# A language-model block on one core: weight units staged over more slots, row maxima turned behind a key piece, feed-forward loads half a turn earlier

**Profile.** One profiled execution on the slowest core, in us unless ns is written; L12 is line 12 of the kernel. 1 busy time (PEld: TensorE's weight loads), 2 busy tenths in 40 slices (PEclk: granted clock), 3 DMA queues, 4 the chain that ended last, 5 costly groups with the idle time before them and its releaser, 6 DMA issues. The chain is left out here.

```text
span 986.7 us, 11863 instructions
## 1 busy us (share of the span) xinstructions
PE 798.6 (81%) x4245; PEld 466.4 (47%) x4245; DVE 668.2 (68%) x987; ACT 441.9 (45%) x623; POOL 469.9 (48%) x356
## 2 busy tenths in 40 slices
PE   3869996889688589789968988988928889888864
PEld 1445664455445345545644644644413445544431
DVE  5634745765585586567558468568543999999993
ACT  1212116416533642452553453452714677777753
POOL 5744013565292455536538258366011256555542
PEclk9575678889798879979969989989869899999996
DMA  5464115116213420620630420510901111120000
GB/s 135 141 153 154 33 45 124 47 55 151 74 54 82 107 66 18 163 79 13 149 99 11 111 75 12 127 29 31 365 21 64 43 62 47 53 65 22 22 22 32
DMA packets 59137, 77.91 MB, mean 79 GB/s; under 512 B 26525, under 2 KB 36919, under 8 KB 58951
## 3 DMA queue, kind: packets, MB, share of 16 engines
q1 hardware_dynamic: 52455, 58.67, 20.8%
q0 software_dynamic: 6624, 18.49, 7.4%
HBM read 34.78 MB, written 16.92 MB: 52 GB/s over the span
## 5 line engine op out<-in xcount | busy, mean ns | idle before, releaser
L391 POOL TENSOR_TENSOR attn_probs<-attn_probs 128x2048 f32<-128x2048 f32 (+3 forms) x70 | 228.9, 3270 | 181.2 <-PE attn_outT L778 109.9
L1055 DVE TENSOR_REDUCE attn_part_max<-attn_work 128x1 f32<-128x512 f32 (+3 forms) x384 | 192.9, 546 | 54.8 <-PE attn_work L740 28.1
L925 ACT ACTIVATE attn_probs<-attn_scoresT 128x1024 f32<-128x1024 f32 (+1 forms) x192 | 151.9, 811 | 137.2 <-PE attn_scoresT L824 86.7
L740 PE MATMUL attn_work<-attn_k_stack,attn_q_stack 96*128 96x512 f32 (+3 forms) x384 | 151.5, 456 | 11.2 <-DVE attn_part_max L1055 8.3
L716 PE MATMUL attn_work<-xT,attn_w 128*128 128x512 f32 x576 | 154.5, 423 | 0.0
L821 PE MATMUL attn_scoresT<-attn_q_stack,attn_k_stack 98*128 98x512 f32 (+3 forms) x384 | 137.7, 433 | 7.7 <-ACT attn_probs L925 5.6
L716 PEld LDWEIGHTS attn_work<-xT,attn_w 128*128 128x128 f32 x576 | 114.1, 204 | 32.7 <-issue 7.4
L740 PEld LDWEIGHTS attn_work<-attn_k_stack,attn_q_stack 96*128 96x128 f32 x384 | 81.8, 221 | 77.0 <-issue 40.5
L1425 PE MATMUL feed_gu<-late,feed_xT 128*128 128x352 bf16 x512 | 85.6, 322 | 24.3 <-DVE feed_gu_sb L1327 24.3
L778 PE MATMUL attn_outT<-attn_probs,attn_v 128*32 128x512 f32 (+3 forms) x768 | 88.9, 537 | 1.4 <-ACT attn_probs L925 1.1
L821 PEld LDWEIGHTS attn_scoresT<-attn_q_stack,attn_k_stack 98*128 98x128 f32 x384 | 78.3, 217 | 24.3 <-ACT attn_probs L925 14.2
(11 more groups left out here) (119 smaller groups left out, 1203.1 us busy)
## 6 DMA issues: line engine op xcount, KB each, us to landing
attn_q_stack<-attn_qk SPq DMA_DIRECT2D x96, 128.0 KB, 2.3
attn_k_stack<-attn_qk POOLq DMA_DIRECT2D x64, 128.0 KB, 4.7
w_rows<-in_L_attn_W_qkv_dram SPq DMA_DIRECT2D x8, 768.0 KB, 4.3
h_scratch<-attn_probs SPq DMA_DIRECT2D x16, 256.0 KB, 2.0
attn_k_stack<-attn_qk SPq DMA_DIRECT2D x32, 128.0 KB, 4.0
attnT_scratch<-attn_attnT SPq DMA_DIRECT2D x16, 256.0 KB, 2.4
xT<-attnT_scratch SPq DMA_DIRECT2D x16, 256.0 KB, 2.8
out_dram<-feed_y SPq DMA_DIRECT2D x16, 256.0 KB, 2.0
```

Of the source, the lines that this page charges most:

```text
L391: eng.tensor_tensor(sums_at(s), sums_at(s), probs[:, PROBS_SLOT[s], :, 0:nq], ALU.add).then_inc(probs_added, 1)
L740: mm = pe.matmul(bank[:, 0:nk], q_stack[u][0:3 * HD, h, t * P:(t + 1) * P], k_stack[u][0:3 * HD, h, k0:k0 + nk], start=True, stop=not diag ...
L925: act.activation(probs[:, PROBS_SLOT[s], hp * 2:hp * 2 + 2, 0:nq], scoresT[hp][:, :, 0:nq], ACT.Exp, scale=SM_SCALE).then_inc(probs_made, 1)
L1055: dve.tensor_reduce(part_max[:, k0 // C, h, t:t + 1], work[u][:, 0:nk], AX_X, ALU.max, negate=True).then_inc(work_free[u], 1)
```

**Starting point.**

- median of 3 runs: 989.04 us (988.2 to 990.2)
- profiled execution: 988.53 us, span 986.7 us
- TensorE matmul (PE) busy: 798.6 us, 81%
- VectorE (DVE) busy: 668.2 us, 68%
- GpSimd (POOL) busy: 469.9 us, 48%
- ScalarE (ACT) busy: 441.9 us, 45%
- mean granted TensorE clock: 0.872
- first and last copy of turned maxima: start at 132.6 and 686.0 us

**Computes.**

```python
h = weight[x] + 2.0 * (lora_A[x] @ lora_B)             # rank 16
qkv = layernorm(h) @ W_qkv.T                           # 16 heads of 32
att = softmax(causal(q @ k.T / sqrt(32)))
h = h + (att @ v) @ W_out.T

z = layernorm(h)                                       # the feed-forward part
scale = max(abs(z)) / (448 * 6)
zr = (z / scale)[:, up_idx]
sx = max(abs(zr), axis=1) / 448;  qx = fp8(zr / sx)
def linear(qx, sx, scale, W, idx):                     # W by rows
    Wr = W[:, idx];  ws = max(abs(Wr), axis=1) / 448
    return qx * sx @ (fp8(Wr / ws) * ws).T * scale
t = silu(linear(.., w_gate, up_idx)[:, down_idx]) * linear(.., w_up, up_idx)[:, down_idx]
h = h + linear(*quantize(t, down_idx), w_down, down_idx)
```

**Patch.** A unit's stages are placed by a new table, which has one column for turns that begin with a gate/up unit ("g") and one for those that begin with a down unit ("d"). Slots below 0 lie in the turn before, slots from 48 on in the turn after. The transposes of the turned maxima move from the last slot of a turn into slot -1 of the next, behind the first of the two pieces of the following turn's k product. The feed-forward loads ("feed" 0: weights, scales, attention output) are issued at slot 34 of the seventh turn instead of slot 0 of the eighth; the transposes of W_out ("o") move from slots 20 to 23 of the eighth turn to slots 4 to 7. The places at which the last rows of a turn are finished move by three or four slots on three engines. At the start TensorE waits for the fp32 identity only, and for the bf16 identity ahead of the first score product. The low-rank product of the embedding runs in fp32 before and after.

```diff
@@ -255,14 +255,14 @@
               for k0 in range(0, (t + 1) * P, C)]
     NSC = len(SCORES)
     SLOTS = 4
-    LAST_SLOT = NS * SLOTS - 1
-
-
-    UNITS, UNITS_OF, UNIT_COLS = [], [], 0
+
+
+    UNITS, UNITS_OF = [], []
     CUT = 6 * P
     PARTS = [(0, CUT), (CUT, I_FF)]
     pairs, downs = iter(range(NI)), iter(range(KC))
-    for plan in ("ggg", "ggg", "ggg", "dg", "dg", "d", "d"):
+    PLANS = ("ggg", "ggg", "ggg", "dg", "dg", "d", "d")
+    for plan in PLANS:
         first = len(UNITS)
         for kind in plan:
             if kind == "g":
@@ -273,9 +273,13 @@
         UNITS_OF.append(range(first, len(UNITS)))
     NU = len(UNITS)
     assert NU == NI + 2 * KC
-    UNIT_AT = [{"load": -18, "max": 2, "bar": 4, "round": 7, "turn": 10},
-               {"load": -16, "max": 3, "bar": 9, "round": 12, "turn": 15},
-               {"load": 9, "max": 11, "bar": 14, "round": 16, "turn": 18}]
+
+    UNIT_AT = {"g": [{"load": -14, "max": 3, "bar": 8, "round": 11, "turn": 20},
+                     {"load": 4, "max": 9, "bar": 13, "round": 17, "turn": 28},
+                     {"load": 13, "max": 18, "bar": 20, "round": 50, "turn": 58}],
+               "d": [{"load": -14, "max": 3, "bar": 9, "round": 12, "turn": 20},
+                     {"load": 4, "max": 8, "bar": 14, "round": 17, "turn": 28},
+                     {"load": 13, "max": 18, "bar": 20, "round": 50, "turn": 58}]}
 
     def unit_width(k):
 
@@ -329,7 +333,7 @@
         half, ahead = ORDER[i + 1], i + 1
         if ahead < TURNS:
             if i >= 0:
-                half[-1] += [(ahead, "k", c) for c in range(NC)]
+                half[-1] = [(ahead, "k", 0)] + half[-1] + [(ahead, "k", c) for c in range(1, NC)]
                 for slot, c in zip(Q_SLOTS, range(NC)):
                     half[slot].append((ahead, "q", c))
             for slot, (kind, c) in zip(V_SLOTS, [(kind, c) for kind in ("v", "vt") for c in range(NC)]):
@@ -342,19 +346,19 @@
                     half[W_SLOT + c].append((None, "xh", c))
             for n in range(NSC):
                 half[FIRST_SCORES + n * (NS * SLOTS - 2 - FIRST_SCORES) // NSC].append((ahead, "s", n))
-            half[LAST_SLOT] += [(ahead, "m", a) for a in range(2)]
+            ORDER[i + 2][-1] += [(ahead, "m", a) for a in range(2)]
         else:
-            half[0].append((None, "feed", 0))
             for r in range(KC):
-                half[20 + r].append((None, "o", r))
-            half[30].append((None, "feed", 1))
+                half[4 + r].append((None, "o", r))
+            half[12].append((None, "feed", 1))
         if 0 <= i < len(UNITS_OF):
-            for k, at in zip(UNITS_OF[i], UNIT_AT):
+            for k, at in zip(UNITS_OF[i], UNIT_AT[PLANS[i][0]]):
                 for stage, slot in at.items():
-                    place = half if slot >= 0 else ORDER[i]
-                    place[slot if slot >= 0 else slot - 1].append((None, "u" + stage, k))
+                    place, slot = divmod(slot, NS * SLOTS)
+                    ORDER[i + 1 + place][slot].append((None, "u" + stage, k))
             if i == len(UNITS_OF) - 1:
-                half[UNIT_AT[1]["turn"] + 2].append((None, "z", 0))
+                half[12].append((None, "z", 0))
+                half[34].append((None, "feed", 0))
 
     for i in range(-1, TURNS):
         plan_half(i)
@@ -564,7 +568,7 @@
         load_w(0)
         sp.dma_start(didx[:, :], down_idx.rearrange("(t p) -> p t", p=P), allow_slow_non_contiguous=True
                      ).then_inc(didx_in, 16)
-        turns(prepare, attend_slot, finish, 10)
+        turns(prepare, attend_slot, finish, 13)
         sp.wait_ge(feed_in, 16 * (2 + 5 + LOADS + 1))
         for c in range(NC):
             sp.wait_ge(attn_stored[c], 16 * TURNS)
@@ -663,7 +667,7 @@
                            fill=MASKED, base=0, pattern=[[1, P]], channel_multiplier=-1
                            ).then_inc(masks_made, 1)
         pool.wait_ge(half_made, 2)
-        turns(prepare, attend_slot, finish, 8)
+        turns(prepare, attend_slot, finish, 11)
 
     @block.tensor
     def _(pe):
@@ -733,6 +737,7 @@
                 u = i % 2
                 if c == 0:
                     if i == 0:
+                        pe.wait_ge(ident_made, 3)
                         pe.wait_ge(masks_made, 6)
                     for k in range(3):
                         pe.wait_ge(stack_in[u][k], stacked(i, k))
@@ -825,8 +830,8 @@
                                    start=False, stop=True)
             mm.then_inc(scoresT_made, 1)
 
+        pe.wait_ge(ident_made, 2)
         pe.wait_ge(lb_in, 16)
-        pe.wait_ge(ident_made, 3)
         turns(prepare, attend_slot, finish, 0)
 
     @block.scalar
@@ -1058,7 +1063,7 @@
 
                     freed(dve, *(NUMBER[i, "s", c - k] for k in range(NB)))
                     if i >= 1:
-                        dve.wait_ge(work_made, NUMBER[i, "k", 0])
+                        dve.wait_ge(work_made, NUMBER[i - 1, "m", 1] + 1)
                     dve.tensor_tensor(neg_max[:, :, :], part_max[:, 0, :, :], part_max[:, 1, :, :],
                                       ALU.min).then_inc(neg_max_made, 1)
                     dve.wait_ge(neg_max_made, i * 3 + 1)
@@ -1096,7 +1101,7 @@
 
         for u in range(2):
             dve.memset(k_stack[u][3 * HD:3 * HD + 2, :, :].bitcast(F32), 1.0).then_inc(ones_made, 1)
-        turns(prepare, attend_slot, finish, 0)
+        turns(prepare, attend_slot, finish, 4)
 
 
 def feed(nc, ctx, identb, feed_weights, woT, attn_in, h_in, h_dram, attnT_dram, out):
```

**Effect.** New time over old: 0.974, so faster.

The changed kernel takes 963.0 us (median of 4 runs, 961.2 to 964.7) against 988.9 us, a ratio of 0.974 with a 95% interval of 0.971 to 0.976. It is 26 us faster. The forecast was 906 us, with a range from 876 to 944 us.

The account below looks back on a forecast made before the run. The prediction took TensorE and what stops it to bound the eight attention turns. From 989 us it took 48 (transposes), 13 (maxima), 25 (clock) and 5 (start), and added 8 for new waits: 906 us, between 876 and 944.

Parts of the forecast that it names:

- What bounds the kernel: Through the eight attention turns: TensorE, running in order, and what stops it, longest at the weight-unit transposes waiting for VectorE's rounding.
- 48 us of time for the waits at the transposes: Weight-unit transposes in the turns: later slots give the rounding about 15 us of lead, removing 48 of 56.6 us.
- 8 us for new waits: Added against the gain: about 8 us of new waits on GpSimd's additions and on the third unit's load.
- The clock: Low-clock stretch after TensorE's stop in each turn: 32 us lost over seven turns, of which 25 us are regained.
- The maxima: Turned maxima at turn ends: the first k piece covers their wait in seven of eight turns, saving 13 us.
- The start: Before the turns: early weight transposes move ahead of the token gathers, saving 5 of 14.3 us for the bf16 identity.
- The early feed-forward loads: Early feed-forward loads, like the output transposes, are off the path and give nothing.
- case for slower: VectorE's gathered-row wait stops TensorE before score maxima in seven turns; early loads delay last maxima: about 995 us, chance 0.03.

**Why the prediction was wrong.**

**The main cause.** The kernel became 26 us faster and not 83, because the new table of unit slots moved TensorE's waits instead of ending them. Put back alone, the old table made the changed kernel only 9.0 us slower (972.0 against 963.0 us), though it brought 54.1 us of waits at the unit transposes back. With all units taken out of the turns and done ahead of them, the seven turns, from the first score product of the first turn to that of the eighth, took 453.7 us; with the old table they took 537.1 and with the new one 528.1 us. So the units cost the turns 83 us in the old slots and 74 us in the new ones, 13.4 us of it TensorE's own transposing of them. The run without units in the turns is a single execution.

**What bounds the kernel: half right.** The forecast said that TensorE bounds the turns, with what stops it. That held: without units in the turns TensorE is busy for 423 of 454 us at a clock of 0.97. But it took a wait at one line for the work of that line. The line is only where TensorE, in its own order, first needs something that VectorE and ScalarE have late.

**The step that failed: 48 us of time for the waits at the transposes.** The waits did go, from 56.6 to 5.7 us, and with the table alone from 54.1 to 5.7 us, so the wait itself was sized right. As a gain it was not: with the clock and the new waits the forecast gave the table 65 us, and it gave 9.0. A unit's row maxima, scaling and rounding stayed in slots 3 to 20, where they had been in slots 2 to 16 (only the third unit's rounding went to slot 2 of the next turn), in the same two queues that also empty TensorE's banks. TensorE's listed waits in the turns fell from 92.2 to 79.2 us in all: 67.2 us went at the transposes and the maxima, and 54.2 us came elsewhere. Of these, 14.1 us stand behind the copy of a transposed unit in the fourth to sixth turns, 8.2 behind the copies of v in the first three, and 13.9 more than before behind VectorE's weight split; 8.3 belong to the moved maxima. Some of this was only uncovered: without any unit in the turns TensorE still waited 9.4 us behind the weight split, where it had waited 2.0 us before the change. The forecast had 8 us for new waits, and named GpSimd's additions and the third unit's load; in the fourth to seventh turns the runs show the second unit's load.

**A cost of the table that the forecast didn't see.** The third unit holds its row buffer until its rounding in the next turn, so the second unit's load moved from the turn before to slot 4, behind the stack transfers in SyncE's queue. With the rounding put at slot 26, the early load alone was worth 21.5 us (980.2 against 1001.7 us), all of it in the fourth to seventh turns. In the changed kernel itself VectorE waits 2.0 us for this load in the fourth turn and 7.3 us in the seventh. The sixth and seventh turns are 5.4 and 6.3 us longer than with the old table; 4 us of the seventh's lie in the wait of the eighth turn's first product (6.2 against 2.2 us), of which more below.

**Why the late rounding is right all the same.** Rounding the third unit at slot 26, with everything else as changed, made the kernel 38.7 us slower (1001.7 against 963.0). There VectorE's first rounding step of each third unit begins under a GpSimd addition and takes 4.2 to 5.2 us instead of 1.22, the score maxima that free TensorE's banks stand behind it, and TensorE waits 36.3 us at the unit transposes for them (5.7 in the changed kernel). The Trainium skill, in "SBUF — State Buffer", section "SBUF: two separate sides", says that VectorE and GpSimd share a pair of SBUF ports as an exclusive lock for a whole instruction, also for a VectorE operation with two SBUF inputs against a GpSimd operation that reads SBUF. By that rule VectorE stands until the addition ends; the trace agrees: each of these slow steps ends 1.1 us after the addition, which is about the time that it takes alone. The late rounding does not keep clear of the additions. In the changed kernel the second step of three of the five third units still takes 4.4 us under one, and in the fourth turn TensorE is busy right through it; in the kernel before, 7 of the 19 second steps took 4.1 to 4.4 us. So slot 26 is bad for what stands behind the step there. How the 38.7 us divide between the longer step and its place was not tried.

**The clock: 25 us forecast, about 2 us from the table.** The mean granted clock of the turns is 0.90 before and after, and 0.92 in the changed kernel with the old table. In the fourth turn TensorE is idle from about 382 to 387 us and the clock falls to 0.50, its lower level; before, it was idle from 415 to 420 us and the clock fell to between 0.58 and 0.74. The idle time stayed, and the low clock with it. The 25 us were also more than there was to have. With the units gone from the turns, TensorE's busy time fell from 454.9 us (old slots) to 423.4, and 13.4 us of that are the unit transposes; by this estimate the clock had some 18 us to give.

**The maxima: 13 us forecast, 13.9 measured,** with the move undone alone (976.9 us). The size was right by luck, for the account was not. The waits at the transposed maxima went from 14.7 to 1.3 us, as forecast, but all waits that the move touches fell by only 2.8 us (19.8 to 17.0), since the second k piece now waits 8.3 us for the first one's bank and the waits for the maxima to land rose from 5.1 to 7.4 us. TensorE's busy time in the turns fell by 10.0 us at a clock of 0.90 instead of 0.88. Why it did is not shown, and the split rests on one profiled execution of each kernel: over four executions of the changed kernel the mean clock goes from 0.879 to 0.892.

**The start: 5 us forecast, 5.9 measured** from the start of the program to the first score product of the first turn. TensorE's 14.3 us for the bf16 identity became 7.5 us for the first weights. No run undid this alone; in five other kernels with the new start the gain was 4.1 to 7.3 us.

**The early feed-forward loads: nothing forecast, about 3.6 us lost.** These loads were issued 14 of a turn's 48 slots earlier, which is under a third of a turn and not half of one. With them, the transposes of W_out and the load of the hidden rows put back, the kernel took 959.4 us. SyncE issues these loads until 654.7 us, and a store after them until 658.2, while the last turn's maxima lie ready at 655.8; their transfers then take 3.1 and 3.6 us to land instead of 2.1. The first score product of the eighth turn waits 6.2 us for them, and 2.3 us with the loads undone. The forecast named this hold-up, but only as part of its case for slower. It is a cost of the loads and the table together: with the old table and the same early loads the product waited 2.2 us.

The parts come near the result: 9.0 for the table, 13.9 for the maxima, 5.9 for the start, less 3.6 for the loads, make 25.2 of 25.9 us. They are not independent, so that the sum fits so well is partly chance: the table's 9.0 us already hold the wait that it brings to the loads.

**What stays open.** How much of the 74 us would go with the second unit loaded early and the third still rounded in the next turn was not tried: it needs a third row buffer. Why the moved maxima shortened TensorE's busy time is open too.

**What to carry to other kernels.**

An engine's longest wait names the place where a late chain is first needed. Before a wait is counted as a gain, follow the chain back through the in-order queues of the engines behind it, and ask what the same late work holds up next; the price of that work is the time of the stretch without it, not the wait at one line. Deferring a stage keeps its buffers: look for the load that can no longer start early, and for what stands ahead of it in its DMA queue.

**What the runs showed of the hardware.**

- A VectorE step with two SBUF inputs takes 1.22 us alone and 4.36 us when it begins under a GpSimd addition; it ends 1.1 us after the addition does. A step that began 1.0 us before an addition kept its 1.22 us (at 370.45 us in the changed kernel). Maxima read from PSUM show no such stretch: nine of them, of mixed shapes, in the same 9.17 us of additions took 546 ns in the mean, as the 384 of the kernel before did.
- Issuing can be long while other transfers run: right behind the loads of 2.8 and 1.4 MB for the feed-forward weights, one broadcast load of the scales holds SyncE's queue for 8.54 us, where four more of its kind behind it take 1.92 us in all and four loads of the attention output 6.21 us. The DMA engines' mean busy share was 0.81 to 1.18 in stretches of 2 to 4 us from 640 to 658 us; that this is what held the queue is argued, not shown. The Trainium skill, in "DMA: Bandwidth & Descriptors", section "Issuing engines are not separate DMA queues", calls the time to initiate a DMA usually small beside the DMA itself; here it was 8.54 of the 15.6 us from issue to landing. The transfers of the maxima, 16 KB each, were issued 2.5 us after their copies had ended, and took 3.1 and 3.6 us to land instead of 2.1.
